# Softmax row sums of an attention stage: accumulating DMAs take over ten of the 25 key blocks

### What is the reference?

```python
# x: (32, 64, 56, 56)
h = batch_norm(bin_conv3x3(x, w_a)); h = batch_norm(bin_conv3x3(h, w_b)); x = x + h
xf = x.reshape(b, c, n)                      # n = 56 * 56 = 3136
q = einsum('oc,bcn->bon', Wq, xf) + bq       # 8 rows
k = einsum('oc,bcn->bon', Wk, xf) + bk
v = einsum('oc,bcn->bon', Wv, xf) + bv       # 64 rows
att = softmax(einsum('bcn,bcm->bnm', q, k), axis=-1)
out = gamma[0] * einsum('bcm,bnm->bcn', v, att).reshape(b, c, h, w) + x
```

### Which lines change?

Blocks 1, 3, 5, ... 19 are added by DMAs, in five pairs. SyncE copies the first pair into a new accumulator of two halves, and GpSimd issues four accumulating DMAs into it, each behind one of its own adds and each waiting until the transfer before it has landed. GpSimd adds the fourteen blocks 0, 2, ... 18, 20 to 23 in 13 operations (17 before), and TensorE's join has four sources (GpSimd's accumulator, the two halves of the DMAs' accumulator, block 24) in place of eight. The exponential of a block that a DMA reads waits for that DMA.

```diff
--- before.py
+++ after.py
@@ -48,8 +48,15 @@
 RING = 3
 
 
-PE_FIRST = 18
-POOL_BLOCKS = list(range(PE_FIRST))
+
+
+DMA_PAIRS = [(1, 3), (5, 7), (9, 11), (13, 15), (17, 19)]
+DMA_BLOCKS = [b for pair in DMA_PAIRS for b in pair]
+DMA_BEHIND = {2: 1, 4: 2, 6: 3, 8: 4}
+DMA_ADDS = len(DMA_PAIRS) - 1
+COPY_STEP = 5
+PE_FIRST = 24
+POOL_BLOCKS = [b for b in range(PE_FIRST) if b not in DMA_BLOCKS]
 POOL_OPS = [tuple(POOL_BLOCKS[:2])] + [(b,) for b in POOL_BLOCKS[2:]]
 POOL_ADDS = len(POOL_OPS)
 
@@ -148,8 +155,9 @@
         kT = [qk[:, :].bitcast(bf16)[:, PADDED * i:PADDED * (i + 1)] for i in range(2, 4)]
         values = sb("values", [128, 2 * PADDED])
         v = [values[:, PADDED * i:PADDED * (i + 1)].rearrange("p (a b) -> p a b", b=128) for i in range(2)]
-        sums = sb("sums", [128, 2, 2, 2 * CW])
-        sum_pool = sums[:, 1]
+        sums = sb("sums", [128, 3, 2, 2 * CW])
+        sum_pool = sums[:, 0]
+        sum_dma = [sums[:, 1], sums[:, 2]]
         part = [sb(f"part{i}", [128, CW], bf16) for i in range(3)]
         z_in4 = sb("z_in4", [CW // 4, 4, 4])
         z_sum = sb("z_sum", [CW // 4, 2, 4])
@@ -234,6 +242,8 @@
         exp_done = sem("exp_done")
         pv_done = sem("pv_done")
         pool_added = sem("pool_added")
+        dma_copied = sem("dma_copied")
+        dma_added = sem("dma_added")
         z_out = sem("z_out")
         z_in = sem("z_in")
         z_joined = sem("z_joined")
@@ -345,6 +355,11 @@
 
         def x2_chunk(s):
             return X2_STEPS.index(s) if s in X2_STEPS else None
+
+        def pair_of(n):
+
+            first, second = DMA_PAIRS[n]
+            return probs[:, first:second + 1:second - first, :, :].rearrange("p s b n -> p s (b n)")
 
         @block.sync
         def _(sp):
@@ -432,6 +447,14 @@
                 sp.wait_ge(z_out, at(p, 16 * CHUNKS, 16 * (c + 1)))
                 sp.dma_start(z_in4[:, :, :], z_dram.rearrange("s (p k) -> p s k", k=4)).then_inc(z_in, 16)
 
+            def copy_pair(p, c):
+
+                if c > 1 or not is_first(p):
+
+                    sp.wait_ge(z_ready, at(p, CHUNKS, c - 1))
+                sp.wait_ge(exp_done, at(p, STEPS, c * BLOCKS + DMA_PAIRS[0][-1] + 1))
+                sp.dma_start(sum_dma[acc_of(p, c)], pair_of(0)).then_inc(dma_copied, 16)
+
             def inverse_to_dram(p, c):
                 sp.wait_ge(inverted, at(p, CHUNKS, c + 1))
                 if c > 0 or not is_first(p):
@@ -460,6 +483,8 @@
             def body(p, carry, prep):
                 tasks, made = misc_of(p, carry, prep)
                 for s in steps_of(prep):
+                    if s < STEPS and s % BLOCKS == COPY_STEP:
+                        copy_pair(p, s // BLOCKS)
                     if at_out := chunk_of(p, s, OUT_LAG + 1, carry):
                         store(*at_out)
                     if at_load := chunk_of(p, s, OUT_LAG + 4, carry):
@@ -534,6 +559,18 @@
                         pool.wait_ge(exp_done, at(p, STEPS, c * BLOCKS + blocks[-1] + 1))
                         sl = [slot(b, 128) for b in blocks]
                         nc.gpsimd.tensor_tensor(acc, sl[0] if n == 0 else acc, sl[-1], ALU.add).then_inc(pool_added, 1)
+                        if n in DMA_BEHIND:
+                            k = DMA_BEHIND[n]
+
+                            if k == 1:
+                                pool.wait_ge(dma_copied, at(p, 16 * CHUNKS, 16 * (c + 1)))
+                                if c > 0 or not is_first(p):
+
+                                    pool.wait_ge(dma_added, at(p, 16 * CHUNKS * DMA_ADDS, 16 * c * DMA_ADDS))
+                            else:
+                                pool.wait_ge(dma_added, at(p, 16 * CHUNKS * DMA_ADDS, 16 * (c * DMA_ADDS + k - 1)))
+                            pool.wait_ge(exp_done, at(p, STEPS, c * BLOCKS + DMA_PAIRS[k][-1] + 1))
+                            nc.gpsimd.dma_start(sum_dma[acc_of(p, c)], pair_of(k), accum_op=ALU.add).then_inc(dma_added, 16)
 
             drive(pool, body)
 
@@ -602,7 +639,8 @@
                     a = acc_of(p, n)
                     pe.wait_ge(exp_done, at(p, STEPS, (n + 1) * BLOCKS))
                     pe.wait_ge(pool_added, at(p, CHUNKS * POOL_ADDS, (n + 1) * POOL_ADDS))
-                    added = [sum_pool[:, a]]
+                    pe.wait_ge(dma_added, at(p, 16 * CHUNKS * DMA_ADDS, 16 * (n + 1) * DMA_ADDS))
+                    added = [sum_pool[:, a], sum_dma[a][:, 0], sum_dma[a][:, 1]]
                     sources = [[acc[:, CW * b:CW * b + CW] for b in range(2)] for acc in added]
                     sources += [[probs[:, j, b, :] for b in range(2)] for j in range(PE_FIRST, BLOCKS)]
 
@@ -806,6 +844,11 @@
                     if j in POOL_BLOCKS:
                         n = [n for n, o in enumerate(POOL_OPS) if j in o][0]
                         act.wait_ge(pool_added, at(p, CHUNKS * POOL_ADDS, (c - 1) * POOL_ADDS + n + 1))
+                    elif j in DMA_PAIRS[0]:
+                        act.wait_ge(dma_copied, at(p, 16 * CHUNKS, 16 * c))
+                    elif j in DMA_BLOCKS:
+                        n = [n for n, o in enumerate(DMA_PAIRS) if j in o][0]
+                        act.wait_ge(dma_added, at(p, 16 * CHUNKS * DMA_ADDS, 16 * ((c - 1) * DMA_ADDS + n)))
                     elif j == PE_FIRST:
                         act.wait_ge(z_ready, at(p, CHUNKS, c))
                 nc.scalar.activation(slot(j, rows), ring[score_slot(p, s)][0:rows, :, 0:CW], ACT.Exp).then_inc(exp_done, 1)
```

### What does the profiler show before the change?

How to read it: one execution, slowest core, us unless ns; L and a number is a source line. 1 busy time by engine, 2 the same in 40 slices (tenths; PEclk the granted TensorE clock), 3 DMA queues, 4 the chain that set the end, 5 groups by cost and what they waited for, 6 DMA issues and landing times.

```text
span 4827.0 us, 77154 instructions
## 1 busy us (share of the span) xinstructions
PE 4717.9 (98%) x29928; PEld 1287.9 (27%) x29928; DVE 3502.9 (73%) x4081; ACT 2999.7 (62%) x3553; POOL 4038.8 (84%) x1922
## 2 busy tenths in 40 slices
PE   7878999999999999999999999999999999999999
PEld 5551222222222222222222222222222222222222
DVE  4559777777777777777777777777777777777772
ACT  8854666666666666666666666666666666666665
POOL 0005998999989899998989899998989999898997
PEclk9987999999999999999999999999999999999999
DMA  9650101010110101010110101011010101001000
GB/s 274 180 148 16 31 19 41 19 41 19 30 29 19 40 21 40 19 42 21 28 31 19 41 19 41 19 30 29 19 41 21 40 19 42 22 20 25 13 13 17
DMA packets 182320, 192.73 MB, mean 40 GB/s; under 512 B 96224, under 2 KB 171328, under 8 KB 179648
## 3 DMA queue, kind: packets, MB, share of 16 engines
q1 hardware_dynamic: 181952, 187.78, 15.6%
HBM read 110.64 MB, written 49.99 MB: 33 GB/s over the span
## 4 chain that ended last, share of the span: by engine, by line
PE 92%; ACT 4%; DMA 2%; DVE 2%; POOL 0%; issue 0%; SPq 0%; POOLq 0%; DVEq 0%; ACTq 0%
PE bank L653 52%; PE ring L639 17%; PE ring L622 11%; PE bank L612 7%; PE bank L594 2%; DMA xbuf<-in_x 1%; DVE maxes L933 1%; ACT values L720 1%; ACT qk L720 1%; ACT sums L720 1%; PE bank L600 1%; ACT big L726 1%; PE ring L555 1%; PE bank L586 1%; POOL sums L536 0%
## 5 line engine op out<-in xcount | busy, mean ns | idle before, releaser
L536 POOL TENSOR_TENSOR sums<-sums,big 128x896 f32<-128x896 f32 x1792 | 3788.6, 2114 | 162.0 <-ACT big L811 23.8
L933 DVE TENSOR_REDUCE maxes<-ring 128x2 f32<-128x896 f32 x2800 | 3036.0, 1090 | 1071.2 <-PE ring L622 1055.9
L811 ACT ACTIVATE big<-ring 128x896 f32<-128x896 f32 (+1 forms) x2800 | 2567.9, 917 | 1681.9 <-PE ring L639 1671.9
L653 PE MATMUL bank<-big,values 128*64 128x448 f32 x11200 | 2720.4, 565 | 0.0
L639 PE MATMUL ring<-qk 51*128 51x448 bf16 x5600 | 1020.1, 361 | 4.6 <-DVE maxes L933 4.3
L622 PE MATMUL ring<-qk 48*128 48x448 bf16 x5600 | 1005.3, 356 | 19.0 <-DVE maxes L933 18.5
L653 PEld LDWEIGHTS bank<-big,values 128*64 128x64 f32 x11200 | 555.2, 134 | 1037.7 <-issue 1037.5
L639 PEld LDWEIGHTS ring<-qk 51*128 51x128 bf16 x5600 | 268.5, 93 | 1864.4 <-issue 1642.7
L536 POOL TENSOR_TENSOR sums<-big 128x896 f32<-128x896 f32 x112 | 233.7, 2086 | 289.9 <-ACT big L811 289.9
L612 PE MATMUL bank<-big,ones 128*32 128x448 f32 x3136 | 361.1, 544 | 0.0
L622 PEld LDWEIGHTS ring<-qk 48*128 48x128 bf16 x5600 | 277.2, 96 | 45.7 <-DVE maxes L933 37.9
(11 more groups left out here) (82 smaller groups left out, 1159.6 us busy)
## 6 DMA issues: line engine op xcount, KB each, us to landing
xbuf<-in_x SPq DMA_DIRECT2D x18, 1568.0 KB, 10.4
big<-inverse_rows SPq DMA_DIRECT2D x224, 112.0 KB, 3.0
out<-xbuf SPq DMA_DIRECT2D x112, 224.0 KB, 2.0
xbuf<-in_x SPq DMA_DIRECT2D x98, 224.0 KB, 2.5
conv_rows<-big SPq DMA_DIRECT2D x16, 784.0 KB, 5.6
big<-conv_rows SPq DMA_DIRECT2D x15, 784.0 KB, 5.4
qk<-part_rows SPq DMA_DIRECT2D x96, 98.0 KB
sums<-sums SPq DMA_DIRECT2D x22, 413.2 KB, 4.1
```

The source lines that it names most:

```text
L536: nc.gpsimd.tensor_tensor(acc, sl[0] if n == 0 else acc, sl[-1], ALU.add).then_inc(pool_added, 1)
L653: m = nc.tensor.matmul(pv[CH * b:CH * b + CH, 0:CW], v[parity(p)][:, j, CH * b:CH * b + CH], probs[:, j, b, :], start=(j == 0), stop=(j == ...
L811: nc.scalar.activation(slot(j, rows), ring[score_slot(p, s)][0:rows, :, 0:CW], ACT.Exp).then_inc(exp_done, 1)
L933: nc.vector.tensor_reduce(maxes[0:rows, :, j, c], ring[slot][0:rows, :, 0:CW], AX, ALU.max).then_inc(reduced, 1)
```

### What were the times without the change?

| | before |
|---|---|
| median of 3 runs | 4832.09 us (4830.1 to 4837.67) |
| the profiled execution's own time | 4828.91 us |
| its span | 4827.0 us |
| TensorE busy | 4717.9 us, 98% |
| GpSimd busy | 4038.8 us, 84% |
| VectorE busy | 3502.9 us, 73% |
| ScalarE busy | 2999.7 us, 62% |
| TensorE's granted clock | 0.985 of full speed |
| chain that ended last | TensorE 92%, the join's matmuls (L612) 7% |
| hardware DMA queue | 187.78 MB, 15.6% of 16 engines |

### Did it help?

Change in run time: +7.8%.

The changed kernel took 5211.22 us (median of 4 runs, 5190.31 to 5225.47) beside 4834.69 us before: a ratio of 1.0776, 95% interval 1.0751 to 1.08, or 377 us more. Its profiled span is 5223.0 us.

What follows compares the result with a forecast made beforehand. GpSimd's in-order queue was to bound each chunk at 15.0 + 25.5 + 1 = 41.5 us, TensorE waiting at the join; 112 x 2.2 = 246 us more gives 5078, predicted as 5080 us, range 4655 to 5480.

Steps and rivals of the forecast that it cites:

- TensorE bounds the attention stage: Attention stage: TensorE busy all 500 us from 2000 to 2500 us, a chunk taking 39.3 us before the change.
- the shorter join: TensorE's join of each chunk: 16 matmul records instead of 32, about 1.5 us less, 168 us over 112 chunks.
- 15.0 + 3T + 1: GpSimd's in-order queue, per chunk: seven adds 15.0 us, three transfers of T each, about 1 us for the fourth issue.
- T: One accumulating transfer from issue to landing: estimated 8.5 us; TensorE stays the limit only under about 7.2 us.
- Late inverse rows: Inverse rows, four small transfers long, arriving late: could take a little of the join saving; no size given.
- the fast side: Transfers inside SBUF staying below 7.2 us, so the whole join saving comes through: 4664 us; chance of faster 0.43.
- the sum: Whole kernel: 112 chunks each 2.2 us longer, 246 us more, 5078 us, predicted as 5080 us.
- TensorE's matmuls take as long as before: TensorE's matmuls: unchanged duration, assumed without being stated; no time was added for slower ones.
- All chunks are 41.5 us: All 112 attention chunks: 15.0 + 25.5 + 1 = 41.5 us each, 2.2 us more than before.

### Why was the prediction right on the side and short on the size?

The main cause of the loss: an accumulating transfer of 896 KB takes 7.6 us from issue to landing where a plain one between the same addresses takes 4.6 us. With only the accumulation taken out, so that the four transfers overwrite, the kernel took 4768 us; as changed it took 5211 us. That is 444 us, more than the whole difference of 377 us to the kernel before. It reaches TensorE in two ways. The profiled spans are 460 us apart; 328 us of that are idle time of TensorE, and 132 us are the same matmuls taking longer (busy 4698 us against 4567), at a granted clock of 0.953 against 0.984.

- TensorE bounds the attention stage, and the shorter join is worth 1.5 us a chunk, 168 us. Right in the term: without any transfers the join took 1.64 us instead of 3.15. The time of that kernel was 4708 us, 128 us under the one before and not 168; most of the difference is a wait of TensorE for VectorE, whose residual additions grew from 851 to 1418 ns each.
- A chunk can't be shorter than seven adds, three transfers and an issue, 15.0 + 3T + 1, on GpSimd's in-order queue. Right as a mechanism: spreading the same issues over more adds, behind adds 2, 5, 8 and 10, took 156 us off, to 5055 us, with transfers as long as before.
- T, one transfer from issue to landing, is 8.5 us. Over-sized: the median was 7.6 us, the mean 7.9. With the median the bound is 15.0 + 22.8 + 1 = 38.8 us; an ordinary chunk measured 39.3 to 41.6, as single transfers took up to 15.9 us, two adds behind an issue take 4.7 us and not 4.3, and other waits of TensorE stand beside this one. The base of the estimate, 6.3 us for a plain transfer, drawn from transfers of 224 and 784 KB before the change, was too high as well: 4.6 us from GpSimd, 4.4 from SyncE. The Trainium skill, "DMA: Bandwidth & Descriptors", section "Anatomy of one DMA — SWDGE (gpsimd) path", has a fit of 2.0 us plus the bytes at 436 GB/s, an estimate of 4.1 us for 896 KB, and the plain transfers that GpSimd issued here agree with it to about half a microsecond.
- Late inverse rows (the rows of 1/Z that come back through DRAM) could take a little of the saving. This step failed: I put them only on the fast side, and priced them at nothing in the sum. They landed in 6.0 us instead of 3.0, and TensorE waited 141 us in front of the next pair's projections for the results behind them, as long as it waited for GpSimd at the join. Once the queue was freed, no longer waiting for them took off 132 us more, from 5055 to 4923 us. With the queue as it was, the same edit took off nothing (5216 us): TensorE's idle time went from the one wait to the other, 300.0 us in front of the join instead of 141.1.
- TensorE's matmuls take as long as before. This step failed too: it was taken for granted, and it alone is as large as what the sum missed. A chunk of 41.5 us where TensorE alone needs 37.8 means 3.7 us of waiting, 414 us in all, and TensorE did stand idle for 407 us of the attention stage (1.3 us before the change). But its granted clock there averaged 0.96 where it had been 1.00, and its 28136 matmuls took 4698 us where the kernel without transfers needed 4551, 147 us more. The sum came out 131 us short (5080 against 5211 us).
- All chunks are 41.5 us. That evened out two kinds. Five of the seven chunks of a pair took 39.3 to 41.6 us and the first two 49.6 and 46.9. In the first of these two, TensorE stood idle for 8.0 us, 4.6 of them in front of the next pair's projections, at a granted clock of 0.92. With transfers that don't add, the first took 41.0 us. That the waiting summed up as forecast was in part luck: T was too long, the late rows and the first two chunks were left out, and these errors pull against one another.
- With the issues spread and the wait for the inverse rows left out together, the kernel's 4923 us are still 155 us above the kernel whose transfers overwrite (4768 us, which keeps the old spacing and the wait for the inverse rows). In the trace of that kernel with both edits TensorE waits 177 us at the join for the last of the four chained transfers. That this chain is the rest was read from the trace and not tried.

### What carries over to other kernels?

Price an accumulating DMA at more than twice the engine time of a copy of its size, and count every place that its length enters: the in-order queue that waits to issue the next one, the small transfers that now queue beside it, and the chain of the accumulations themselves. Where TensorE begins to wait, look at its granted clock as well: here 407 us of idle time came with 147 us of slower matmuls. An edit that removes one of several such waits may show nothing until the others are gone, so test them together as well as alone. The shorter join would have paid (4768 us against 4836) if the DMAs had not had to add, but a kernel whose transfers overwrite leaves blocks out of the sums: it is a measure of the cost and not a way out.

### What did the runs show of the hardware?

- Accumulating, SBUF to SBUF, 896 KB in 128 partitions by 2 rows of 3584 bytes: 7.1 us at least, 7.6 in the median, 272 packets, 5.2 us of 16 engines. Plain, same addresses, same issuer: 4.1, 4.6, 144 packets, 2.4 us.
- TensorE's granted clock, means over the profiled execution: 0.985 before, 0.953 as changed, 0.966 with the issues spread, 0.973 with the wait for the inverse rows left out as well, 0.984 with plain transfers, 0.986 without transfers. The more TensorE waits, the lower it is, though not in strict order: with only the wait for the inverse rows left out it was 0.948, with 390 us of TensorE idle in the attention stage against 407 as changed. What it costs shows in the same matmuls: those of probabilities by values took 574 ns in the mean as changed and 565 without transfers.
- GpSimd's issue of an accumulating transfer is recorded as 1.20 us, yet its next add starts 0.77 us after the issue; a pair of adds there takes 4.70 us where it takes 4.25 elsewhere in the same chunk.
- VectorE next to GpSimd: the residual addition, 448 elements with two operands in SBUF, had a median of 669 ns before and of 1590 ns without the transfers, with the same instruction and GpSimd adding less, not more. A tensor_scalar of 8 elements averaged 1692 ns, and the reciprocal in its place 192 ns, while the reduction from PSUM kept its 1090 ns. The Trainium skill, "SBUF — State Buffer", section "Who interferes with whom", names a VectorE instruction with two SBUF inputs as one that contends with a GpSimd instruction that reads SBUF, a tensor_scalar as one that can contend for the port pair that the two engines share, and on this chip the reduction as one that never does; the three durations agree. Why the collisions became more frequent when GpSimd had less to do was not tried; in the trace its adds then stand apart, most of them starting when an exponential ends.
